# Gated recurrence and ternary feed-forward in one kernel: a tangent form for the first tile, beta sums as row products, a PSUM operand for xn, and another order of weight loads

## The edit

For tile 0, sigmoid(y) is written as (1 + tanh(y/2))/2: one Tanh follows each of the first two Gelus, `term` takes two steps, the initial state is doubled and `mixed` halves. The sums of W times beta come from a product of W's rows with a broadcast beta on VectorE, instead of weighted transposes and matmuls with ones. For tiles 1 to 3, xn takes its factor from PSUM, in a slot that the read product writes afterwards. Wb and Wc are loaded before W1. With these the order of the opening changes on every engine.

```diff
@@ loads (SyncE)
-            sp.dma_start(w1_rows..., W1...).then_inc(w1_loaded, 16)
             for i, w in ((1, Wb), (2, Wc)):
                 sp.dma_start(w_proj[:, i * KB:(i + 1) * KB, :], ...)
+            sp.dma_start(w1_rows..., W1...).then_inc(w1_loaded, 16)
...
-            sp.wait_ge(proj_loaded[2], 16)
+            sp.wait_ge(w1_loaded, 16)
             load_x(1)
@@ ScalarE
+            act.dma_start(beta_rows[:], beta.rearrange("(a d) -> a d", a=1).broadcast_to([P, D])
+                          ).then_inc(beta_loaded, 16)
...
-            high_weights(slot[0], 0, KB, 1)
+            high_weights(turned_first, 0, KB, 1)
             high_first(0, z_turned, slot[2], z_hi[0], z_hi_first)
             magnitude_sums(0, w1_rows, magnitudes, w1_loaded)
             high_first(1, z_turned, slot[3], z_hi[0], z_hi_first)
-            for k in range(KB):
-                half = slice(k * FF, (k + 1) * FF)
-                magnitude_sums(1 + k, w2_rows[:, half], magnitudes[:, half], w2_loaded[k])
-            high_weights(slot[2], KB, NPROJ, 2)
+            high_weights(turned_rest, KB, NPROJ, 2)
...
+            def balance(e):
+                act.wait_ge(log_done, e + 1)
+                nc.scalar.activation(keep[:, e, :], keep[:, e, :], ACT.Tanh, scale=0.5).then_inc(keep_done, 1)
...
-            gates(0)
+            first_gates()       # four Sigmoids of 512 columns, one per half and block
             high_first(0, x_turned, x_turn_slot[0], x_hi, x_hi_first)
-            log(0, 0)
+            for k in range(KB):
+                half = slice(k * FF, (k + 1) * FF)
+                magnitude_sums(1 + k, w2_rows[:, half], magnitudes[:, half], w2_loaded[k])
             high_first(1, x_turned, x_turn_slot[1], x_hi, x_hi_first)
-            log(0, 1)
-            keeps(0)
+            for e in range(KB):
+                log(0, e)
...
-                    if f >= 1:
+                    if t == 0 and f < KB:
+                        balance(f)
+                    elif t == 0 and f < G_BUFFERS:
+                        g_high(t, f - KB)
+                        if f == G_BUFFERS - 1:
+                            g_high(t, f - 1)
+                    elif f >= 1:
                         g_high(t, f - 1)
-                    if t + 1 < TILES and f == (3 if t == 0 else 1):
+                    if t + 1 < TILES and f == (4 if t == 0 else 1):
                         high_z(t + 1)
@@ TensorE
-            keep_warm(16)
-            turn_weights(slot[0], 0, 1)
-            keep_warm(8)
-            pe.wait_ge(par_loaded, 16 * 7)
+            keep_warm(14)
+            pe.wait_ge(par_loaded, 16 * 6)
             nc.tensor.transpose(slot[1][:, 0:NPAR], par_rows[:], ident[0:NPAR, 0:NPAR]).then_inc(par_turned, 1)
-            pe.wait_ge(rsqrts_done, 1)
-            keep_warm(12)
-            for h in range(2):
-                pe.wait_ge(zn_done, HSUBS * (h + 1))
-                turn_half(h, zn, slot[2 + h], z_turned)
-                if h == 0:
-                    sum_beta(slot[1][:, HALF + KB:HALF + 2 * KB], 0, KB)
+            keep_warm(8)
+            turn_weights(turned_first, 0, 1)
+            keep_warm(4)
+            pe.wait_ge(zn_done, HSUBS)
+            turn_half(0, zn, slot[2], z_turned)
+            turn_weights(turned_rest, 1, 3)
+            pe.wait_ge(zn_done, SUBS)
+            turn_half(1, zn, slot[3], z_turned)
...
             project_gates_half(0)     # after: both high passes first, then both low ones
-            average_magnitude(0, 1, slot[1][:, HALF:HALF + 1])
-            turn_weights(slot[2], 1, 3)
+            average_magnitude(0, 1, slot[2][:, HALF:HALF + 1])
             project_gates_half(1)
             turn_half(0, xn, x_turn_slot[0], x_turned)
-            average_magnitude(1, 1 + KB, slot[0][:, HALF:HALF + 1])
+            turn_half(1, xn, x_turn_slot[1], x_turned)
             project(0, in_slot, KB).then_inc(in_summed, 1)
-            turn_half(1, xn, x_turn_slot[1], x_turned)
-            sum_beta(slot[0][:, HALF + KB:HALF + NPROJ], KB, NPROJ)
+            average_magnitude(1, 1 + KB, slot[0][:, HALF:HALF + 1])
             project(0, read_slot, 2 * KB).then_inc(read_summed, 1)
...
             def project_read(t, e):
+                if e == (1 if t == 0 else 0) and t + 1 < TILES:
+                    pe.wait_ge(xn_done, SUBS * (t + 2))
...
-                    if f == (4 if t == 0 else 5):
+                    if f == 5:
                         project_in(t, 1)
-                    if f == 5:
+                    if f == (6 if t == 0 else 5):
                         project_read(t, 1)
@@ VectorE
             def first_norm(t):
                 dve.wait_ge(rsqrts_done, t + 2)
+                dve.wait_ge(gate_done, KB * t)
+                if t == 1:
+                    dve.wait_ge(read_done, 1)
+                nc.vector.tensor_copy(read_slot[:, 0:SUBS], rsqrts[:, t, 0, :]).then_inc(rsqrts_placed, 1)
...
                 for s in range(SUBS):
-                    norm(xn, 0, t, s, xn_done)
+                    nc.vector.scalar_tensor_tensor(xn[:, s, :], tile_rows(t, s, 1), minus_mean[:, t, s:s + 1],
+                                                   read_slot[:, s:s + 1].broadcast_to([P, D]),
+                                                   ALU.add, ALU.mult).then_inc(xn_done, 1)
...
-            def weigh_beta(src, j0, j1):
...
+            def sum_beta(j0, j1):
+                for j in range(j0, j1):
+                    nc.vector.scalar_tensor_tensor(w_beta[:, j, :], w_proj[:, j, :], 1.0, beta_rows[:], ALU.mult, ALU.mult,
+                                                   accum_out=beta_sums[:, j:j + 1]).then_inc(beta_summed, 1)
...
+                if t == 0:
+                    nc.vector.scalar_tensor_tensor(keep[:, e, :], in_slot[:], bias, keep[:, e, :],
+                                                   ALU.add, ALU.mult).then_inc(share_done, 1)
+                    nc.vector.scalar_tensor_tensor(in_slot[:], in_slot[:], bias, keep[:, e, :],
+                                                   ALU.add, ALU.add).then_inc(term_done, 1)
...
             place_zero(0)
             decay(0, 0)
+            low_first(0, x_hi, x_lo, x_turn_slot[0], x_hi_first, x_lo_first)
+            decay(0, 1)
             scale(1, slot[0][:, HALF:HALF + 1])
-            decay(0, 1)
-            low_first(0, x_hi, x_lo, x_turn_slot[0], x_hi_first, x_lo_first)
             low_first(1, x_hi, x_lo, x_turn_slot[1], x_hi_first, x_lo_first)
```

More of the change, by code:

```diff
@@ L41, in build @@
     assert L == 1024 and KB == 2 and FB == 8 and D == 2 * P and FF == L and TILES >= 3
-    PROJ_BIAS, STATE0, B2, BETA, B1 = 0, NPROJ, NPROJ + KB, NPROJ + 2 * KB, NPROJ + 3 * KB
+    PROJ_BIAS, STATE0, B2, B1 = 0, NPROJ, NPROJ + KB, NPROJ + 2 * KB
     NPAR = B1 + FB
@@ L103, in build @@
         gamma_scaled = sb("gamma_scaled", [P, KB])
-        ones = sb("ones", [P, 1])
+        state_doubled = sb("state_doubled", [P, KB])
+        beta_rows = sb("beta_rows", [P, D])
+        beta_sums = sb("beta_sums", [P, NPROJ])
         abs_sums = sb("abs_sums", [P, 1 + KB])
@@ L148, in build @@
         par_scaled_made = sem("par_scaled_made")
-        beta_weighted = sem("beta_weighted")
+        beta_loaded = sem("beta_loaded")
+        state_doubled_made = sem("state_doubled_made")
         beta_summed = sem("beta_summed")
@@ L157, in build @@
         w1_ternary = sem("w1_ternary")
-        w1_turned = sem("w1_turned")
+        w1_turned = [sem(f"w1_turned{h}") for h in range(2)]
         w2_rounded = sem("w2_rounded")
@@ L167, in build @@
         shifts_done = sem("shifts_done")
+        rsqrts_placed = sem("rsqrts_placed")
         zero_placed = sem("zero_placed")
@@ L186, in build @@
         x_lo_turned = sem("x_lo_turned")
+        first_gate_summed = sem("first_gate_summed")
+        first_gate_done = sem("first_gate_done")
         gate_summed = sem("gate_summed")
@@ L194, in build @@
         read_summed = sem("read_summed")
+        share_done = sem("share_done")
         term_done = sem("term_done")
@@ L218, in block_sums, with first_gate, zero_column @@
             return slot[2][:, 0:D] if last_block(t, s) else pair_sums(s // 2)[:, s % 2 * D:(s % 2 + 1) * D]
-        def gate_slot(t, e):
-            return slot[e] if t == 0 else slot[2 + e]
+        def first_gate(h, e):
+            return slot[e][:, 0:HALF] if h == 0 else slot[2][:, e * HALF:(e + 1) * HALF]
+        def zero_column(t):
+            return slot[0 if t == 0 else 2][:, 0:1]
         in_slot, read_slot = slot[2], slot[3]
         x_turn_slot = (slot[3], slot[1])
+        turned_first = [slot[0][:, k * D:(k + 1) * D] for k in range(KB)]
+        turned_rest = [slot[k][:, HALF:L] for k in range(KB)]
         def pair_sums(i):
@@ L243, in _ @@
                              w.rearrange("(k p) d -> p k d", p=P)).then_inc(proj_loaded[i], 16)
+            sp.dma_start(w1_rows.rearrange("p (f d) -> p f d", d=D),
```

(207 more changed lines are left out.)

14 lines of the change are left out of this document (5 added, 9 removed).

## What the kernel has to compute

```python
xn = layernorm(X)
Z  = layernorm(xn) * gamma + beta            # the second normalization
A  = sigmoid(Z @ Wa.T + ba);  P = cumprod(A, axis=1)
S  = cumsum((Z @ Wb.T + bb) / (P + 1e-8), axis=1)
h  = P * (h0 + S)
attn = (Z @ Wc.T + bc) * h + xn
ffn  = gelu(xn @ ternary(W1).T + b1) @ ternary(W2).T + b2
out  = X + attn + ffn
```

## Baseline

| | before |
|---|---|
| time, median of 3 | 204.31 us |
| time of the profiled execution | 205.98 us |
| its span on the chip | 203.9 us |
| TensorE busy (PE) | 196.8 us, 97% |
| VectorE busy (DVE) | 134.4 us, 66% |
| ScalarE busy (ACT) | 139.8 us, 69% |
| GpSimd busy (POOL) | 137.3 us, 67% |
| granted TensorE clock | 1.00 |

### One profiled run, no edit

How to read it: one execution, slowest core, us unless ns; L and a number is a source line. 1 busy time by engine, 2 the same in 40 slices (tenths; PEclk the granted TensorE clock), 3 DMA queues, 4 the chain that set the end, 5 groups by cost and what they waited for, 6 DMA issues and landing times.

```text
span 203.9 us, 3151 instructions
## 1 busy us (share of the span) xinstructions
PE 196.8 (97%) x1232; PEld 123.4 (61%) x1232; DVE 134.4 (66%) x184; ACT 139.8 (69%) x133; POOL 137.3 (67%) x131
## 2 busy tenths in 40 slices
PE   5699999999999999999999999999999999999994
PEld 4485664445858844444689744444689744446994
DVE  3886999999999587779996446867172225281023
ACT  2149999996967979956947579948978057729100
POOL 1647998999999899793989815674980035655600
PEclk9999999999999999999999999999999999999999
DMA  6996279550555414051631315053801300000014
GB/s 178 275 334 196 51 188 211 171 101 2 113 99 103 154 51 93 13 103 26 117 66 51 103 56 103 0 103 59 150 0 51 130 28 0 0 0 3 0 60 146
DMA packets 39961, 18.81 MB, mean 92 GB/s; under 512 B 29686, under 2 KB 39692, under 8 KB 39948
## 3 DMA queue, kind: packets, MB, share of 16 engines
q1 hardware_dynamic: 39904, 18.62, 36.7%
q10 hardware_dynamic: 44, 0.01, 0.0%
HBM read 7.09 MB, written 4.19 MB: 55 GB/s over the span
## 4 chain that ended last, share of the span: by engine, by line
PE 73%; POOL 8%; ACT 6%; DVE 6%; DMA 2%; issue 2%; SPq 1%; ACTq 0%; POOLq 0%
PE slot L663 25%; PE slot L563 23%; PE slot L649 19%; POOL g_lo L373 4%; PE slot L656 3%; ACT g_hi L478 2%; DMA gelu<-in_L_attn_Wa_dram 2%; DVE keep L838 2%; POOL zn L330 2%; ACT g_lo L426 2%; PE slot L584 2%; POOL rsqrts L317 1%; DVE bn L734 1%; ACT gelu L498 1%; SPq L235 1%
## 5 line engine op out<-in xcount | busy, mean ns | idle before, releaser
L373 POOL TENSOR_TENSOR g_lo<-gelu,g_hi 128x1024 f16<-128x1024 f32 x32 | 73.3, 2314 | 40.9 <-ACT g_hi L478 40.8
L498 ACT ACTIVATE gelu<-slot,par 128x1024 f32<-128x1024 f32 x32 | 35.6, 1113 | 29.6 <-PE slot L649 29.5
L649 PE MATMUL slot<-x_hi,w1T 128*128 128x512 f16 x128 | 38.1, 379 | 0.0
L649 PE MATMUL slot<-x_lo,w1T 128*128 128x512 f16 x128 | 38.1, 379 | 0.0
L663 PE MATMUL slot<-w2T,g_lo 128*128 128x256 f16 x256 | 33.2, 273 | 0.0
L478 ACT CAST g_hi<-gelu 128x1024 f16<-128x1024 f32 x32 | 32.8, 1040 | 0.0
L663 PE MATMUL slot<-w2T,g_hi 128*128 128x256 f16 x256 | 28.9, 273 | 0.5 <-ACT g_hi L478 0.5
L877 DVE TENSOR_TENSOR rows<-slot,rows 128x512 f32<-128x512 f32 x15 | 10.3, 690 | 28.5 <-PE slot L656 27.0
L663 PEld LDWEIGHTS slot<-w2T,g_hi 128*128 128x128 f16 x256 | 24.9, 98 | 4.7 <-ACT g_hi L478 1.1
L663 PEld LDWEIGHTS slot<-w2T,g_lo 128*128 128x128 f16 x256 | 25.0, 98 | 2.8
L563 PE MATMUL slot<-z_hi,w_hi 128*128 128x512 f16 x88 | 22.6, 379 | 0.1
(11 more groups left out here) (91 smaller groups left out, 255.9 us busy)
## 6 DMA issues: line engine op xcount, KB each, us to landing
out_dram<-rows SPq DMA_DIRECT2D x15, 256.0 KB, 2.1
rows<-in_L_attn_X_dram SPq DMA_DIRECT2D x3, 1024.0 KB, 6.4
rows<-in_L_attn_X_dram SPq DMA_DIRECT2D x4, 256.0 KB, 3.5
g_hi<-in_L_ffn_W_dram SPq DMA_DIRECT2D x1, 1024.0 KB, 6.5
gate<-in_L_ffn_W_dram SPq DMA_DIRECT2D x2, 512.0 KB, 7.9
gelu<-in_L_attn_Wa_dram SPq DMA_DIRECT2D x1, 256.0 KB, 4.8
gelu<-in_L_attn_Wb_dram SPq DMA_DIRECT2D x1, 256.0 KB, 6.8
gelu<-in_L_attn_Wc_dram SPq DMA_DIRECT2D x1, 256.0 KB, 6.9
```

Of the source, the lines that this page charges most:

```text
L373: nc.gpsimd.tensor_tensor(g_lo[:, f, :], gelu[:, f % G_BUFFERS, :], g_hi[:, f, :], ALU.subtract).then_inc(g_lo_done, 1)
L498: nc.scalar.activation(gelu[:, f % G_BUFFERS, :], slot[f % 2][:], ACT.Gelu, bias=par[:, B1 + f:B1 + f + 1], scale=1.0 / ROW_SCALE).then_in ...
L649: mm = nc.tensor.matmul(dst[:, c], w1T[:, f, k, :], xs[:, half_subs(half), k, :], start=(k == 0 and n == 0), stop=(k == KB - 1 and n == 1))
```

## Forecast, written ahead of the run

TensorE was taken to set the pace, with its 2.7 us slack behind GpSimd's g_lo bounding the opening's 3.7 us gain: 204.3 less about 2.6 gives 201.7 us, range 200.2 to 203.6.

## Measured

The kernel now needs 5.8% more time.

The changed kernel takes 216.69 us (median of 4 runs, 216.32 to 217.15), against 204.35 us before: a ratio of 1.0581, 95% interval 1.0515 to 1.0646. It is slower, by 12.3 us. The profiled execution took 217.15 us; its span is 215.3 us, 11.4 longer than before.

A forecast was written before the change was run, and what follows sets the result against it.

The forecast's parts named there:

- TensorE sets the pace, and relief reaches the end unless another engine cannot follow: TensorE, busy from 10 us to the end with about half a microsecond of waits, passes on what the opening gives back.
- The failed step: Tile 0: TensorE's g_lo pass has 2.7 us slack behind GpSimd, bounding the gain unless PSUM xn lets GpSimd run faster.
- the second W2 scale: Ahead of GpSimd's zn and g_lo chain: comes no earlier, so that chain, 19.0 us ending at 59.24, hardly moves.
- The opening: TensorE's start: first gate product near 13.2 us instead of 14.66, first up-projection near 26.6 instead of 30.31, 3.7 us gained.
- The rival on the slow side, table loads between the first Gelus: ScalarE, tile 0: Tangent and Gelu in different tables, four loads of 1.28 us, about 206 us; 0.09 on slower overall.
- The read product's new wait for xn: TensorE, later tiles: the read product's extra wait for xn should be met in time; those tiles shift as a whole.

## Afterwards

### Why the prediction was wrong

The forecast was 201.7 us, 200.2 to 203.6, with 0.85 on faster; the kernel took 216.69 us.

**The main cause.** VectorE's low part of z for tile 1 (z_lo), a step of about 2.2 us that reads two tensors in SBUF, was kept waiting while GpSimd ran the low parts of Gelu (g_lo), eight steps of 2.13 us back to back, of which z_lo sat out seven. It took 16.58 us instead of 4.21. The second half of tile 0's state, behind it in VectorE's order, came late; TensorE stood still for 9.74 us, then ran most of the next gates at half the clock (1.2 GHz), which took 2.77 us more. With one wait on GpSimd, ahead of its third g_lo step, that lets z_lo through, the kernel took 206.66 us, against 205.13 before and 216.69 for the change as it was.

The Trainium skill, page "SBUF — State Buffer", section "Who interferes with whom", says that VectorE with two SBUF inputs, or in a mode of two ports, and GpSimd lock one shared port pair for whole instructions. The traces agree: xn with its factor in PSUM (a scalar_tensor_tensor) took 0.475 us beside running g_lo steps, with the factor in SBUF (a tensor_scalar) 2.22. The second has one SBUF tensor, so by that rule it would run in a mode of two ports; no run here shows the mode. By the same page of the Trainium skill, section "Summary: rules for kernel authors", the one that issues second is blocked until the first has finished; here z_lo stayed blocked over seven g_lo steps, and the measurement decides.

**TensorE sets the pace, and relief reaches the end unless another engine cannot follow: right, and the exception came.** VectorE could not follow.

**The failed step** is the one that took GpSimd's g_lo chain as the only bound on the gain, with a slack of 2.7 us ahead of TensorE's g_lo pass, and hoped for more if xn, with its factor in PSUM, let GpSimd run faster; VectorE's own chain to the state got no term. GpSimd did run faster: the chain took 16.74 us instead of 19.0 and ended at 58.2 instead of 59.24. But the time that GpSimd no longer gave up was port time that VectorE had been getting. In the kernel before, three xn steps got in, one each time GpSimd passed from one g_lo step to the next, and z_lo after them; with their factor in PSUM they leave the port alone, GpSimd's row closes up, and z_lo meets it anew. Taking xn's factor from PSUM alone, put into the kernel before, brought z_lo to 16.89 us and the kernel to 213.98.

Taking that part out of the change did not save it (213.25 us). The rest delays VectorE by itself, as the traces read; no run takes its parts one by one. The forecast had the second W2 scale come no earlier; it came later. GpSimd makes W2 ternary from 27.26 us instead of 25.28 and holds up VectorE's moments (two of their small steps took 1.01 and 1.03 us instead of 0.16 and 0.17), its g_lo chain begins at 41.49 instead of 40.24, and the tangent form puts two steps of 1.3 us where one was. With xn's factor back in SBUF, the xn steps began at 41.49 us instead of 37.55 (some 1.2 us of that from a lowered clock in the opening of that execution), and five of them waited for a g_lo step each, so the state was late again, by 6.34 us on TensorE.

**The opening was oversized.** The first gate product came at 13.47 us (forecast 13.2, before 14.66), but the first up-projection at 27.99, not 26.6, so 2.3 us were gained and not 3.7. W1 behind Wb and Wc took 8.4 us to land instead of 6.5; its magnitudes began at 15.13 instead of 14.06, and the second half of the gates, behind them, at 18.10. By the end of the ups about 1.0 us was left: the down product began at 48.34 instead of 49.33. Four up-projections, from 31.77 to 37.61, came 0.2 to 0.3 us late each, behind the Gelu that frees their slot.

**The rival on the slow side, table loads between the first Gelus, was the wrong one.** Tanh between Gelus loaded no table: Gelu at 30.60, Tanh at 31.61 and Gelu at 32.55 us follow without a load. The read product's new wait for xn cost 0.20 us, so it was met nearly in time, as the forecast had it.

What stays open is the rule by which a hand-over is won. A VectorE step that arrived inside the row of g_lo steps was passed over until the row ended in three kernels, yet one step of z_lo's kind (the low part of x), in the kernel with the wait on GpSimd, got in at the next hand-over and took 4.04 us.

### What to carry to other kernels

When two engines share a port, ask of every step that is made to leave the port what its going does to the other engine's row: a gap that seemed only to slow one engine may have been what let the next step of the other in. A step on the critical path is at risk when it is issued into an unbroken row of the other engine. Give the row a wait at that place, which here took the kernel from 216.69 to 206.66 us; starting the step before the row is another way, which no run here tried. And where an engine works in order, look behind the step that you move: what counts is the last step in the queue that TensorE waits for.

### What the runs showed of the hardware

- A VectorE step can lose the port many times in a row: 16.58, 16.89 and 10.76 us for steps of 2.2, 2.2 and 0.40 us, while each g_lo step kept its 2.12 to 2.15 us. In the kernel before and in the change with xn's factor back in SBUF, xn steps that already alternated with GpSimd got in at every hand-over, for 2.22 us each.
- In the changed kernel the granted clock stood at 0.50 from 61 to 70.5 us: it fell while TensorE, after its last matmul at 55.7, stood still, and was back at 1.00 from 74 us on.
- Tanh between two Gelus loaded no table in these runs (1.05 us for 1024 columns).
